# A transformer layer and an RWKV layer on one core: first-layer norms move to ScalarE, second-layer norms get buffers of their own, late unread products go, and every engine gets a new order

**Profile.** The page is one execution under the profiler, slowest core; times in us unless marked ns, Lnnn a source line. Parts: engine busy times, 40 slices in busy tenths (PEclk is TensorE's granted clock), DMA queues, the critical chain, the costliest instruction groups (busy, mean ns, idle before and its releaser), DMA issues. The chain is left out here.

```text
span 359.6 us, 6369 instructions
## 1 busy us (share of the span) xinstructions
PE 320.2 (89%) x2410; PEld 233.5 (65%) x2410; DVE 260.9 (73%) x543; ACT 161.3 (45%) x329; POOL 107.8 (30%) x105
## 2 busy tenths in 40 slices
PE   8898798999989999999999999999999869587635
PEld 3677576887658588766775888667657636244324
DVE  4276885666669987869897798679994563897452
ACT  1584954594336464345527476455053142301111
POOL 4255552271630242168140221491300005201000
PEclk9999999999999999999999999999999999969868
DMA  7685500000000000001000000000000000000000
GB/s 212 201 290 184 187 2 0 31 3 0 3 0 0 2 3 0 3 0 60 2 0 0 2 1 3 2 0 2 3 29 0 0 2 0 0 1 31 0 0 30
DMA packets 6222, 11.58 MB, mean 32 GB/s; under 512 B 1840, under 2 KB 5168, under 8 KB 5680
## 3 DMA queue, kind: packets, MB, share of 16 engines
q1 hardware_dynamic: 6192, 11.18, 9.4%
HBM read 10.13 MB, written 1.05 MB: 31 GB/s over the span
## 5 line engine op out<-in xcount | busy, mean ns | idle before, releaser
L523 PE MATMUL bank<-hT,W 128*128 128x256 f32 x224 | 52.9, 384 | 2.5 <-ACT hT L839 2.3
L523 PEld LDWEIGHTS bank<-hT,W 128*128 128x128 f32 x224 | 41.4, 190 | 12.4 <-ACT hT L839 4.8
L1225 DVE TENSOR_TENSOR_SCAN wkv<-dec,wkv 128x512 f32<-128x512 f32 x32 | 38.4, 1216 | 0.2
L1371 POOL TENSOR_TENSOR probs<-probs,mask1b 128x512 f32<-128x512 f32 x16 | 21.4, 1358 | 54.9 <-DVE probs L1101 54.9
L1386 POOL TENSOR_TENSOR xm<-xm,xe 128x512 f32<-128x512 f32 x20 | 24.0, 1220 | 41.3 <-DVE xm L1191 41.3
L523 PE MATMUL bank<-xm,W 128*128 128x256 f32 (+1 forms) x144 | 34.9, 386 | 1.6 <-POOL xm L1386 0.8
L523 PEld LDWEIGHTS bank<-xm,W 128*128 128x128 f32 (+1 forms) x144 | 25.4, 184 | 10.7 <-issue 3.9
L1101 DVE TENSOR_TENSOR probs<-bank,mask 128x512 f32<-128x512 f32 x32 | 20.5, 684 | 13.5 <-issue 7.9
L523 PE MATMUL bank<-W,hidden 128*128 128x256 f32 x128 | 29.4, 379 | 0.0
L1106 DVE TENSOR_REDUCE row_max<-probs 128x8 f32<-128x512 f32 x32 | 21.7, 678 | 8.6 <-POOL probs L1371 8.5
L1215 DVE TENSOR_TENSOR wkv<-bank,kT 128x504 f32<-128x504 f32 x32 | 20.7, 671 | 9.9 <-issue 6.0
(11 more groups left out here) (127 smaller groups left out, 608.1 us busy)
## 6 DMA issues: line engine op xcount, KB each, us to landing
W<-weights_dram SPq DMA_DIRECT2D x1, 2048.0 KB, 8.4
W<-weights_dram SPq DMA_DIRECT2D x2, 1024.0 KB, 5.0
W<-weights_dram SPq DMA_DIRECT2D x1, 1280.0 KB, 7.6
x_in<-x_in_dram SPq DMA_DIRECT2D x4, 256.0 KB, 4.1
ctx_in<-ctxT_dram SPq DMA_DIRECT2D x4, 256.0 KB, 4.8
out_dram<-result SPq DMA_DIRECT2D x4, 256.0 KB, 2.1
W<-weights_dram SPq DMA_DIRECT2D x1, 768.0 KB, 6.3
W<-weights_dram SPq DMA_DIRECT2D x1, 480.0 KB, 3.5
```

The lines of the kernel that those rows point to most:

```text
L523: return nc.tensor.matmul(o, lhsT, rhs, start=start, stop=stop, **kw)
L1225: v.tensor_tensor_scan(line, dec[:, :, :].rearrange("p c t -> p (c t)"), line, 0.0, ALU.mult, ALU.add).then_inc(s_scanned, 1)
L1371: g.tensor_tensor(pr, pr, mask_of(a, n, mask1b, mask2b), ALU.add).then_inc(s_biased[n % 2], 1)
```

**Starting point.**

- time, median of 3 runs: 362.28 us (361.56 to 362.49)
- profiled execution: time, span: 361.42 us, 359.6 us
- TensorE products (PE): 320.2 us busy, 89%
- VectorE (DVE): 260.9 us, 73%
- ScalarE (ACT): 161.3 us, 45%
- GpSimd (POOL): 107.8 us, 30%
- mean granted TensorE clock: 0.975 of full

**Task.**

```python
# first layer
ln = layernorm(x, ln1_s, ln1_b);  q, k, v = split(ln @ w_qkv + b_qkv)
x = x + merge_heads(attention(q, k, v, ltor_mask)) @ w_ao + b_ao          # 16 heads of 16
ln = layernorm(x, ln2_s, ln2_b);  q = ln @ w_q + b_q;  k, v = split(encoder @ w_kv + b_kv)
x = x + merge_heads(attention(q, k, v, cross_mask)) @ w_co + b_co
x = x + gelu(layernorm(x, ln3_s, ln3_b) @ w1 + b1) @ w2 + b2
# second layer
xa = _ln(x, ln1_w, ln1_b);  sx = shifted(xa) - xa
xxx = tanh((xa + sx * maa_x) @ maa_w1) -> five mixes: xm = xa + sx * (maa_stack + xxx @ maa_w2)
w = exp(-exp(time_decay + tanh(xw @ td_w1) @ td_w2));  r, k, v, g from xr, xk, xv, xg
for t:  out = r_t . (u * k_t v_t + s);  s = k_t v_t + w_t * s             # 32 heads of 8
x1 = x + (headnorm(out) * silu(g)) @ Wo.T
xc = _ln(x1, ln2_w, ln2_b);  sx2 = shifted(xc) - xc
return x1 + sigmoid((xc + sx2*mix_r) @ Wfr.T) * (square(relu((xc + sx2*mix_k) @ Wfk.T)) @ Wfv.T)
```

**Patch.** The twelve late `warm` steps are gone. The first layer's `norm` (the scaling) moves from VectorE to ScalarE, as one activation per tile with scale rstd and bias -mean x rstd; for that VectorE writes the negated mean, and GpSimd multiplies it by rstd behind the inverse root. The two norms of the second layer get separate buffers and semaphores for statistics, variance, inverse root and normed tile, and the residual between the layers (`x_mid`) is held twice. The lists of all engines are written anew. Some second-layer buffers are laid out by token tile. Steps take tile ranges from `PARTS`, by which a group could be halved; `HALVED` is empty, so every part is a whole group.

```diff
@@ -17,7 +17,7 @@
-WARM_FIRST, WARM = 5, 17
+WARM_FIRST, WARM = 5, 5
...
+HALVED = set()
+PARTS = [(g, t, k) for g in range(GROUPS) for t, k in ([(0, 1), (1, 1)] if g in HALVED else [(0, TT)])]
+LAST = len(PARTS) - 1
...
     "pe": """
...
-    attended_turn.0.3:0 norm_turn.3.2:5 warm.5.0:6 attention_out.0.3:0 ffn_key.0.1:5 lora_in.0.2:0 norm_turn.1.3:6
-    mix.0.2:0741 query.1.3:2 decay_in.0.2:7 scores.1.3:2405 scores_rest.1.3 kvr.0.2:7 warm.6.0:4 kvr.1.2:0 decay_out.0.2:4
-    spread.0.2:05 spread.1.2:72 warm.7.0:3 kvr.2.2:0 probs_turn.4.3:5 ffn_gate.0.1:3 bonus.0.2:7 probs_turn.5.3:5
-    probs_turn.6.3:0 weigh.4.3:34 weigh.5.3 probs_turn.7.3:0 warm.8.0:5 weigh.6.3 weigh.7.3 spread.2.2:50 mix.4.2:2
-    attended_turn.1.3:4 spread.3.2:31 attention_out.1.3:2 warm.9.0:3 ffn_value.0.1:0 gate_in.0.2:3 warm.10.0:0
-    norm_turn.2.3:2 wkv_sum.0.2:0 wkv_sum.1.2 mlp_up.0.3:2 wkv_sum.2.2 mlp_up.1.3:1 wkv_bonus.0.2 wkv_sum.3.2 mlp_up.2.3:1
-    heads_turn.0.2:0 mlp_up.3.3:2 warm.11.0:1 mlp_down.0.3:7 mlp_down.1.3 y_turn.0.2:0 mlp_down.2.3 wkv_out.0.2:0
-    mlp_down.3.3 warm.12.0:0 norm_turn.4.2:0 warm.13.0:7 norm_turn.3.3:7 ffn_key.0.2:0 lora_in.0.3:7 mix.0.3:0312
-    ffn_gate.0.2:7 decay_in.0.3:3 kvr.0.3:7 kvr.1.3:3 decay_out.0.3:7 spread.0.3:32 spread.1.3:10 spread.2.3:45 kvr.2.3:2
-    spread.3.3:17 wkv_sum.0.3:1 bonus.0.3:5 ffn_value.0.2:4 wkv_sum.1.3 wkv_sum.2.3 mix.4.3:5 wkv_bonus.0.3 wkv_sum.3.3
-    heads_turn.0.3:5 gate_in.0.3:1 warm.14.0:4 warm.15.0:7 warm.16.0:4 y_turn.0.3:4 wkv_out.0.3:4 norm_turn.4.3:4
-    ffn_key_last.0.3:41 ffn_gate.0.3:4 ffn_value.0.3:1""",
...
+    attention_out.0.3:2 ffn_key.0.1:0 lora_in.0.2:2 value.1.3:6 norm_turn.1.3:2 mix.0.2:7541 query.1.3:3 decay_in.0.2:5
+    scores.1.3:3472 scores_rest.1.3 kvr.0.2:5 kvr.1.2:4 decay_out.0.2:0 spread.0.2:42 spread.1.2:57 kvr.2.2:3
+    probs_turn.4.3:0 ffn_gate.0.1:4 mix.4.2:2 probs_turn.5.3:7 bonus.0.2:0 probs_turn.6.3:4 weigh.4.3:75 probs_turn.7.3:6
+    weigh.5.3 weigh.6.3 weigh.7.3 spread.2.2:06 attended_turn.1.3:7 attention_out.1.3:5 ffn_value.0.1:7 spread.3.2:52
+    wkv_sum.0.2:7 gate_in.0.2:4 norm_turn.2.3:6 wkv_sum.1.2 mlp_up.0.3:5 mlp_up.1.3:6 wkv_sum.2.2 wkv_bonus.0.2 wkv_sum.3.2
+    mlp_up.2.3:6 heads_turn.0.2:7 mlp_down.0.3:5 mlp_up.3.3:2 mlp_down.1.3 y_turn.0.2:2 mlp_down.2.3 wkv_out.0.2:2
+    mlp_down.3.3 norm_turn.4.2:5 norm_turn.3.3:2 ffn_key.0.2:5 lora_in.0.3:2 mix.0.3:4760 ffn_gate.0.2:2 decay_in.0.3:7
+    kvr.0.3:6 kvr.1.3:0 decay_out.0.3:5 spread.0.3:07 spread.1.3:64 kvr.2.3:3 spread.2.3:67 bonus.0.3:4 spread.3.3:76
+    wkv_sum.0.3:3 wkv_sum.1.3 ffn_value.0.2:4 wkv_sum.2.3 wkv_bonus.0.3 wkv_sum.3.3 mix.4.3:4 heads_turn.0.3:6 gate_in.0.3:4
+    y_turn.0.3:3 wkv_out.0.3:3 norm_turn.4.3:3 ffn_key_last.0.3:34 ffn_gate.0.3:3 ffn_value.0.3:4""",
...
     "act": """
-    normed.0.0 normed.0.1 key_out.0.0 query_out.0.0 key_out.0.1 probs_exp.0.0 value_out.0.0 probs_exp.1.0 probs_out.0.0
...
+    norm.0.0 normed.0.0 norm.0.1 normed.0.1 key_out.0.0 query_out.0.0 key_out.0.1 probs_exp.0.0 value_out.0.0 probs_out.0.0
...
     "dve": """
-    init_idle.0.0 norm_stats.0.0 norm_moments.0.0 norm_var.0.0 norm_stats.0.1 norm_moments.0.1 norm.0.0 norm_var.0.1
...
+    init_idle.0.0 norm_stats.0.0 norm_moments.0.0 norm_var.0.0 norm_stats.0.1 norm_moments.0.1 norm_var.0.1 init_masks.0.0
...
+    gated.0.2 wkv_residual.0.2 norm_stats.4.2 norm_moments.4.2 norm_var.4.2 residual.2.3 norm_stats.3.3 norm.4.2
+    norm_moments.3.3 norm_var.3.3 norm.3.3 shift.1.2 lerp_key.0.2 lerp_gate.0.2 shift.0.3 lerp_in.0.3 mixing.0.3 mixing.1.3
+    mixing.2.3 mixing.3.3 kv.0.3 kv.1.3 kv.2.3 scan.0.3 scan.1.3 kv.3.3 kv.4.3 kv.5.3 scan.2.3 prod.0.3 prod.1.3 scan.3.3
...
     "pool": """
-    rsqrt.0.0 rsqrt.0.1 bias_residual.0.0 mask_bias.0.0 mask_bias.1.0 mask_bias.2.0 mask_bias.3.0 mask_bias.0.1
...
+    rsqrt.0.0 rsqrt.0.1 bias_residual.0.1 bias_residual.0.0 mask_bias.0.0 mask_bias.1.0 mask_bias.2.0 mask_bias.3.0
...
+def old(n):
+
+    mine = tiles(n)
+    return max([m + 1 for m in range(n) if tiles(m).start < mine.stop and mine.start < tiles(m).stop], default=0)
...
-        x_mid = sb("x_mid", P, TT, E)
+        x_mid = sb("x_mid", P, 2, TT, E)
         x_bias = sb("x_bias", P, 2, TT, E)
         ctx_in = sb("ctx_in", P, HALF, T)
-        stats = sb("stats", P, 3, TT, 6)
-        moments = sb("moments", P, 3, TT, 2)
-        var_eps = sb("var_eps", P, 3, TT)
-        rstd = sb("rstd", P, 3, TT)
-        xn = sb("xn", P, 3, TT, E)
+        stats = sb("stats", P, 4, TT, 6)
+        moments = sb("moments", P, 4, TT, 2)
+        var_eps = sb("var_eps", P, 4, TT)
+        rstd = sb("rstd", P, 4, TT)
+        neg_mean = sb("neg_mean", P, 2, TT)
+        bias_mean = sb("bias_mean", P, 2, TT)
+        xn = sb("xn", P, 4, TT, E)
...
-        kT = sb("kT", P, HALF, T)
+        kT = sb("kT", P, TT, HALF, P)
...
+            def norm(i, n):
+
+                act.wait_ge(s_l0_rstd[n % 2], 2 * (3 * (n // 2) + i + 1))
+                if i or n > 1:
+                    act.wait_ge(s_l0_normT[n % 2], 3 * (n // 2) + i)
+                src = (x_in if i == 0 else x_res)[:, n % 2]
+                for t in range(TT):
+                    last = A(xn[:, n % 2, t, :], src[:, t, :], ACT.Identity, scale=rstd[:, n % 2, t:t + 1], bias=bias_mean[:, n % 2, t:t + 1])
+                last.then_inc(s_l0_norm[n % 2], 1)
...
             def norm_var(i, n):
 
-                which = 2 if i >= 3 else n % 2
-                dve.wait_ge(s_moments[which], 2 * n + i - 2 if i >= 3 else 3 * (n // 2) + i + 1)
+                which = i - 1 if i >= 3 else n % 2
+                dve.wait_ge(s_moments[which], n + 1 if i >= 3 else 3 * (n // 2) + i + 1)
                 if i >= 3:
-                    if i == 4 or n:
-                        dve.wait_ge(s_l1_rstd, 2 * n + i - 3)
-                    v.tensor_scalar(var_eps[:, 2, :], moments[:, 2, :, 1], EPS, None, ALU.add).then_inc(s_l1_var, 1)
+                    if old(n):
+                        dve.wait_ge(s_l1_rstd[i - 3], old(n))
+                    v.tensor_scalar(var_eps[:, which, tiles(n)], moments[:, which, tiles(n), 1], EPS, None, ALU.add).then_inc(s_l1_var[i - 3], 1)
                 else:
                     if i or n > 1:
-                        dve.wait_ge(s_l0_rstd[n % 2], 3 * (n // 2) + i)
-                    v.tensor_scalar(var_eps[:, n % 2, :], moments[:, n % 2, :, 1], EPS, None, ALU.add).then_inc(s_l0_var[n % 2], 1)
+                        dve.wait_ge(s_l0_rstd[n % 2], 2 * (3 * (n // 2) + i))
+                    v.tensor_scalar(neg_mean[:, n % 2, :], moments[:, which, :, 0], -1.0, None, ALU.mult)
+                    v.tensor_scalar(var_eps[:, which, :], moments[:, which, :, 1], EPS, None, ALU.add).then_inc(s_l0_var[n % 2], 1)
 
             def norm(i, n):
 
-                which = 2 if i >= 3 else n % 2
-                if i >= 3:
-                    dve.wait_ge(s_l1_rstd, 2 * n + i - 2)
-                    if i == 4 or n:
-                        dve.wait_ge(s_l1_normT, 2 * n + i - 3)
-                else:
-                    dve.wait_ge(s_l0_rstd[n % 2], 3 * (n // 2) + i + 1)
-                    if i or n > 1:
-                        dve.wait_ge(s_l0_normT[n % 2], 3 * (n // 2) + i)
-                src = (x_in[:, n % 2], x_res[:, n % 2], x_res[:, n % 2], x_mid, x1)[i]
-                for t in range(TT):
-                    last = v.tensor_scalar(xn[:, which, t, :], src[:, t, :], moments[:, which, t, 0:1], rstd[:, which, t:t + 1],
+                which = i - 1
+                dve.wait_ge(s_l1_rstd[i - 3], n + 1)
+                if old(n):
+                    dve.wait_ge(s_l1_normT[i - 3], old(n))
+                for t in norm_tiles(i, n):
+                    last = v.tensor_scalar(xn[:, which, t, :], norm_src(i, n)[:, t, :], moments[:, which, t, 0:1], rstd[:, which, t:t + 1],
                                            ALU.subtract, ALU.mult)
-                last.then_inc(s_l1_norm if which == 2 else s_l0_norm[n % 2], 1)
+                last.then_inc(s_l1_norm[i - 3], 1)
...
                 if i == 2:
                     dve.wait_ge(s_w2_mm[n % 2], 4 * (n // 2) + 4)
-                    if n:
-                        dve.wait_ge(s_x1_done, n)
+                    if n > 1:
+                        dve.wait_ge(s_x1_done, parts_of(n - 1))
                 else:
                     dve.wait_ge(s_ao_mm[n % 2], 2 * (n // 2) + i + 1)
                 dve.wait_ge(s_x_biased[n % 2], 3 * (n // 2) + i + 1)
-                use, dst = (("attention_out0", x_res[:, n % 2]), ("attention_out1", x_res[:, n % 2]), ("mlp_down", x_mid))[i]
+                use, dst = (("attention_out0", x_res[:, n % 2]), ("attention_out1", x_res[:, n % 2]), ("mlp_down", x_mid[:, n % 2]))[i]
...
             def rsqrt(i, n):
 
                 if i >= 3:
-                    pool.wait_ge(s_l1_var, 2 * n + i - 2)
-                    if i == 4 or n:
-                        pool.wait_ge(s_l1_norm, 2 * n + i - 3)
```

(195 more changed lines are left out.)

456 lines of the change are left out of this document (225 added, 231 removed).

**After the run.** The edit cost 1.2% of the run time.

The changed kernel took 366.75 us (median of 4 runs, 364.43 to 368.83) against 362.21 us before (median of 4): ratio 1.0124, 95% interval 1.0084 to 1.0164. It is slower by 4.5 us or 1.2%, where 5.8 us less was forecast, and it lies outside the range of 350 to 364.

A forecast was written before the change was run, and what follows sets the result against it. TensorE was taken to bound the kernel until about 285 us, then one chain of VectorE and TensorE in turn. Terms: -6.4 - 2.5 + 1.1 + 2.0 = -5.8 us, so 356.5 us, range 350 to 364.

The forecast's parts named there:

- Five products "stand in waits for VectorE and give nothing": Two removed products at 285 to 289 us and three in a row at 331.62 us; removing them gains nothing.
- The clock takes back 2 us: Last 24 products, partly slow, lose 2 us more once the three products before the tail are gone.
- The prediction's strongest way to slower: Clock falls at 285 to 289 us, 290 to 310 stretches, tail wholly at half clock: about 366 us; slower overall 0.22.
- Seven products in the full stretch give 6.4 us: Six up to 262 us, one at 275 us: 7 x 0.91 = 6.4 us of TensorE, the bounding engine, go.
- Norms on ScalarE, buffers and order give 2.5 us and cost 1.1 us: VectorE's shorter queue, looser buffers and order gain 2.5 us, a guess; the longer norm chain loses 1.1 us.
- a longer norm chain: First layer's norms: a second GpSimd operation before ScalarE may start loses 1.1 us, mostly at the start.
- The part the prediction gave to GpSimd: Each first-layer norm needs a second GpSimd operation of about 0.7 us before ScalarE may start.
- the one of 4.38 us that the prediction named: TensorE's wait before 315 to 320 us, a stretch that ran at a clock of 0.50.

**Why the prediction was wrong.**

The main cause of the 4.5 us is the loss of five of the twelve removed products, the five that stood in waits for VectorE. With those five alone put back, the changed kernel took 362.15 us instead of 366.75, ratio 0.9999 to the kernel before, although each is work that nothing reads. They kept TensorE's granted clock up: from 290 to 298 us the clock was 1.00 before, 0.57 in the changed kernel, and 1.00 with the five put back; from 342 to 359 us it was 0.80, 0.51 and 0.80. Not every run shows the second: with the five alone kept in the kernel before, one profiled run had 1.00 and 0.70. But from the second-layer residual of group 2 (near 285 us), behind which all five stand, to the last instruction, the four kernels that hold them took 72.07 to 73.66 us, and the three without them 75.61 to 76.09. A clock of 0.5 in the rows is the lower of TensorE's two levels, 1.2 GHz for 2.4. The Trainium skill (TensorE: Matmul & The Clock Gate, Part 1: The HAM clock gate) states that the default is throttled and that activity releases it. The traces agree: the clock fell where the unread products were taken out of the waits, and rose again where they were put back.

- **Five products "stand in waits for VectorE and give nothing": this step failed.** The prediction priced a removed instruction by its place in the queue alone. Taken out of the kernel before with nothing else changed, all twelve together made it slower, 365.25 us, ratio 1.0088 (1.006 to 1.0116); keeping the five brings it to 361.67. So by the medians the five are worth 3.6 us there and 4.6 us in the changed kernel; between the fastest runs it is 3.8 us (363.86 and 360.07) and 3.7 us (364.43 and 360.69). In the changed kernel the two at 286 to 290 us gave 2.2 us of it and the three near 333 us 2.4 us.
- **The clock takes back 2 us: right mechanism, too small.** The five products measured 3.6 to 4.6 us. The prediction counted only products in the tail. The loss begins earlier, at 290 us, where the feed-forward key's eight products took 3.39 us instead of 1.99. With 0.5 and 1.0 as the only levels, the time at the lower one is by estimate twice the missing clock times the span: 2 x 0.025 x 359.6 = 18 us before, 2 x 0.057 x 365.8 = 42 us after. The prediction's strongest way to slower, named with 366 us, had this mechanism, and its time came out. Its extent did not: the clock fell at 290 us, but it was back at 0.99 from 298 to 318 us and at 1.00 from 328 to 341, so the tail didn't run wholly at half clock. That the time fits so well is in part luck: two earlier stretches of low clock, at 40 and 256 us, which the prediction didn't name, took 3.0 us of the profiled run.
- **Seven products in the full stretch give 6.4 us: wrong bound.** TensorE was busy 78.3 of 80 us from 180 to 260 us, but part of that was these products themselves, sitting where TensorE would have waited for VectorE. With the seven taken out of the kernel before, TensorE's busy time from 215 to 284 us fell from 67.39 to 63.36 us, waits for VectorE took its place, and the time was 361.67 us, ratio 0.9994 (0.9959 to 1.0029): no gain that can be measured by the medians, and about 1.0 us between runs at the same mean clock of 0.975.
- **Norms on ScalarE, buffers and order give 2.5 us and cost 1.1 us: not seen.** At the same filling, five products each, the changed kernel took 362.15 us and the kernel before 361.67, and their intervals overlap. VectorE's busy time did fall, by 9.6 us in the profile, but the end didn't move. Of the 1.1 us for a longer norm chain nothing is shown: the first second-layer input of group 0 did start later (81.16 us before, 83.35 with the new order and five products put back), but with the norms back on VectorE in that order it started no earlier, at 83.87 us. The part the prediction gave to GpSimd was mis-sized: the new multiplication takes 0.19 us, not 0.7, while a norm tile takes 0.60 us on ScalarE for 0.41 on VectorE.

By medians, taken one after the other, the steps of the change are: the seven products taken out -0.7 us, the five taken out +3.6, the rest of the change +1.5, in sum +4.4. The first and the last are within the spread of the runs. The profiled runs tell where the time went, each with one run: up to group 2's residual, taking the seven out made the old order 1.4 us earlier, the new order with the same products was 0.6 later, and the two early stretches of low clock took 3.0 more; behind the residual the tail took 3.75 us longer. The early stretches are not owed to the five products, which come later; the same instructions of TensorE ran at full clock in another run. So the five explain the tail, and part of the rest varies from run to run.

What stays open: how the +1.5 us divide among norms, buffers, order and the clock's variation. With the norms moved back to VectorE in the new order the kernel took 369.97 us, so in that order ScalarE is the better place; but the order was written for it, and the norms alone weren't tried in the old order.

**What to carry to other kernels.**

Before deleting work that nothing reads, look at the granted clock behind the waits in which it stands: an unread product in a wait can cost nothing and hold the clock for the chain behind it, while the same product elsewhere cost little in one order and much of its length in another. To price one that only costs, compare runs at the same mean clock, because the clock also differs from run to run. An engine that is 98% busy is a bound only if its busy time is needed work; take filler out of the count and read what it would wait for. When engine load is taken off (9.6 us of VectorE here), name the wait that ends earlier for it, or count nothing.

**What the runs showed of the hardware.**

The granted clock fell behind waits shorter than the one of 4.38 us that the prediction named, several of them near each other: behind one of 2.39 us at 290 us, and in the changed kernel's profile also at 256 us, behind a wait of 0.93 us, where the clock of 256 to 260 us was 0.57. It doesn't fall each time: the changed kernel and the one with five products put back have the same instructions on TensorE up to 284 us, and the first shows a clock of 0.66 from 40 to 45 us and 0.57 from 256 to 260, where the second, in its profiled run, stayed at 1.00 with the same wait of 0.93 us. What decides it stays open. Group 0's first second-layer input started 1.48 us later with the dip (84.83 for 83.35 us). The spread of the times goes with it: the changed kernel's four runs went from 364.43 us at a mean clock of 0.956 to 368.83 at 0.940.

The price of an unread product depends on the order around it. Between runs at a mean clock of about 0.975, the seven cost about 1.0 us in the old order (361.15 to 361.18 us with them, 360.07 to 360.27 without) and about 4.2 us in the new one (364.98 in one run with them, 360.69 to 360.86 without).
